# Edges compared once, scattered last tile first, and the layers' meetings rebuilt in a four-layer graph network

## The diff under test

No output changes. Within a group of four tiles, no tile is compared with the tiles in front of it in the group any more; each is compared with itself and those behind it, and a group's tiles are scattered in the order 3, 2, 1, 0, interleaved over four groups, each after the tile behind it has landed. VectorE takes 256, 128, 256 and 256 columns of the four tiles, ScalarE 384 and 256 of the first two. Of the 13 fills of wmat with zeros, four (nine before) are issued ahead of the layers, after the compares of round 24 of 28; the others are cut into pieces spread over windows 1 to 20. Weighing begins in window 21 (15 before), not in the first and last window of a layer. The last group's counts are stored at half the row length. Y of the last four blocks of a layer is written straight into SBUF; three blocks of a layer (two and a part before) are finished in the first window of the next, with their items given by `turns`. The next layer's weights are loaded by the SyncE queue instead of the ScalarE one. The last stage loads counts into a ring of 10 chunks of two blocks instead of 2 chunks of ten.

```diff
-CD = 10
+CD = 2
+RINGD = 10
...
-WZ = 30
-WS = 15
-WEARLY = 9
+WS = 21
+WEARLY = 4
+KEPT = 46
+PACED = [(W, n) for W in range(1, 21) if W % 13 not in (0, 12) for n in range(0, 25, 2)]
...
+def stride(W):
+
+    return 512 if W % NGD < NGD - 1 else 256
...
+    def last_first():
+
+        for j in range(NQ + 3):
+            for s in (3, 2, 1, 0):
+                if 0 <= j - 3 + s < NQ:
+                    yield j - 3 + s, s
...
+    def turns(W):
+
+
+        g = W % NGD
+        if g == 0:
+            return {10 * j + 9: (W, j) for j in range(16)} if W else {}
+        step, n = (12, 16) if g == NGD - 1 else (10, 20)
+        at = {step * j + 9: (W, j - 1) for j in range(1, n)}
+        if g > 1:
+            at[9] = (W - 1, 19)
+        return at
+
+    def block_of(W, t):
+        l, g = divmod(W, NGD)
+        return (NB * l - 3 if g == 0 else NB * l + 4 * (g - 1)) + t // 5
+
+    def blocks_in(l, g):
...
+        sp.wait_ge(S.eqd, TC - 4 * RT)
         for G in range(WEARLY):
             sp.dma_start(wmat[G * 128 * NBW:(G + 1) * 128 * NBW, :].rearrange("(p i) c -> p (i c)", i=NBW)
                          .rearrange("p (k n) -> p k n", n=1024),
@@ -357,16 +426,20 @@
...
+        def weights_in(l, k):
+            for dst, v in layer_weights(l)[k:k + 4]:
+                sp.dma_start(dst, v).then_inc(S.weights_loaded, 16)
+
...
-            for B in range(max(first, first + blocks_of(c) - 3), first + blocks_of(c)):
...
+            n = min(4, KEPT - 4 * c)
+            for B in range(max(first, first + n - 3), first + n):
+                sp.wait_ge(y_st[y_place(B) % 3], 16 * (y_place(B) // 3 + 1))
...
-                sp.dma_start(ring[:, q % RING, :, :],
-                             cmat[g * 6400:(g + 1) * 6400, :].rearrange("(p i) c -> p i c", i=NB)
-                             [:, CH * n:CH * n + CH, :]).then_inc(ring_ld[q % RING], 16)
-                if q >= WZ and (q - WZ) % 2 == 0 and (q - WZ) // 2 < (NGD - WEARLY) * NBW // 2:
-                    G, i = divmod((q - WZ) // 2, NBW // 2)
+                sp.dma_start(ring[:, q % RING, 0:CH * stride(W)], counts_of(cmat, W)[:, CH * n * stride(W):CH * (n + 1) * stride(W)])\
+                    .then_inc(ring_ld[q % RING], 16)
+                if (W, n) in PACED and PACED.index((W, n)) < (NGD - WEARLY) * NBW // 2:
+                    G, i = divmod(PACED.index((W, n)), NBW // 2)
                     G += WEARLY
                     sp.dma_start(wmat[G * 128 * NBW:(G + 1) * 128 * NBW, :].rearrange("(p i) c -> p i c", i=NBW)
                                  [:, 2 * i:2 * i + 2, :], nought[:, :].bitcast(f32).unsqueeze(1).broadcast_to([128, 2, 512]))\
@@ -405,10 +477,13 @@
                 if g == 0 and l > 0:
                     if n % 2 == 0 and n <= 12:
                         y_load(l, 4 + n // 2)
-                    if n == 19:
+                    if n == 16:
                         y_load(l, 11)
-                    if n == 23:
-                        y_load(l, 12)
+                    if n == NCHUNK - 1:
+                        sp.wait_ge(S.h2, NB * l)
+                        weights_in(l, 0)
+                if g == 1 and l > 0 and n < 2:
+                    weights_in(l, 4 + 4 * n)
         for k in range(3):
             sp.wait_ge(h_st[k], stores_of_group(max(W for W in range(WINDOWS) if W % 3 == k)))
...
@@ -452,13 +527,17 @@
...
+            t = 4 * G + s
+            if s == 3 and t % RT == 3:
                 pool.wait_ge(S.idx_ready, t // RT + 1)
-            if t >= 4:
-                pool.wait_ge(scattered[t % 4], 16 * (t // 4))
+            if s < 3:
+                pool.wait_ge(scattered[s + 1], 16 * (G + 1))
+            if G:
+                pool.wait_ge(scattered[s], 16 * G)
             pool.indirect_dma_start(celem, bass.IndirectOffsetOnAxis(ap=idx[:, t:t + 1], axis=0), cnt[:, t:t + 1],
-                                    None).then_inc(scattered[t % 4], 16)
+                                    None).then_inc(scattered[s], 16)
...
-        for q in range(NQ):
-            if q % 4 == 0:
+        for q, s in last_first():
+            if s == 3 and q % 4 == 0:
                 pool.wait_ge(S.w_at_in, 16 * (q // 4 + 1))
                 if q + 4 < NQ:
                     places_in(q // 4 + 1)
-            for s in range(4):
-                pool.wait_ge(S.w_sums, 4 * q + s + 1)
-                if q:
-                    pool.wait_ge(w_sc[s], 16 * q)
-                pool.indirect_dma_start(welem, bass.IndirectOffsetOnAxis(ap=w_at[:, q // 4 % 3, q % 4 * 4 + s:q % 4 * 4 + s + 1], axis=0),
-                                        w_val[:, q % 4, s:s + 1], None).then_inc(w_sc[s], 16)
-            if q + 2 < NQ:
+            if s == 3:
+                pool.wait_ge(S.w_sums, 4 * q + 4)
+            else:
...
         for t in range(TC):
+            r, s = t // RT, t % 4
             if t % RT == 2 and RT <= t < TC - RT:
-                codes(t // RT + 1)
+                codes(r + 1)
             if t % RT == 4 and t >= RT:
-                keep_alike(t // RT - 1)
-            n = 128 * (t % 4 if t % 4 else 1)
-            act.wait_ge(S.dot_a, t + 1)
-            if t >= 4:
-                act.wait_ge(S.eqa, t - 3)
-            act_fn(junk_a[:, t % 4, 0:n], PS[:, 5 + t % 3, 0:n], ACT.Relu, scale=-1.0, bias=one32[:, 0:1],
-                   accum_out=val_a[:, t:t + 1]).then_inc(S.eqa, 1)
+                keep_alike(r - 1)
+            if s < 2:
+                n, at = 128 * (3 - s), 128 + JAT[s] + 128
+                e = by_scalar(t) - 1
+                act.wait_ge(S.dot_a, e + 1)
+                if t % RT == 0 and r >= 2:
+                    act.wait_ge(jm_st[r % 2], 16 * (r // 2))
+                act_fn(junk_d[:, r % 2, t % RT // 4, at:at + n], PS[:, 4 + e % 4, 0:n], ACT.Relu, scale=-1.0,
+                       bias=one32[:, 0:1], accum_out=val_a[:, t:t + 1]).then_inc(S.eqa, 1)
...
+            if b >= KEPT:
+
+                act.wait_ge(S.mdone, NCHUNK * (NGD * (B // NB + 1) - 1) + b // CH + 1)
+                act_fn(Y[0:PB, b, 0, :], hg[0:PB, W % 3, b % 4, :], ACT.Copy, scale=dinv[0:PB, b:b + 1]).then_inc(S.hi, 1)
+                return
...
             if t >= 4:
                 pe.wait_ge(S.eqd, t - 3)
-            at = t - r * RT
+            at, n = t - r * RT, 128 if s == 1 else 256
             mine = code_u[:, k, at * 128:(at + 1) * 128]
 
-            n = 4 - s + (s == 3)
-            nc.tensor.matmul(PS[:, s, 0:n * 128], mine, code_v[:, k, (at + 1) * 128:(at + 1 + n) * 128], start=True,
+            first = at + (s > 0)
+            nc.tensor.matmul(PS[:, s, 0:n], mine, code_v[:, k, first * 128:first * 128 + n], start=True,
                              stop=True).then_inc(S.dot_d, 1)
-            if t >= 3:
-                pe.wait_ge(S.eqa, t - 2)
-            n = s if s else 1
-            nc.tensor.matmul(PS[:, 5 + t % 3, 0:n * 128], mine, code_v[:, k, (at + 1 - n) * 128:(at + 1) * 128],
-                             start=True, stop=True).then_inc(S.dot_a, 1)
+            if s < 2:
+                e, n = by_scalar(t) - 1, 128 * (3 - s)
+                if e >= 4:
+                    pe.wait_ge(S.eqa, e - 3)
+                nc.tensor.matmul(PS[:, 4 + e % 4, 0:n], mine, code_v[:, k, (at + 2) * 128:(at + 2) * 128 + n], start=True,
+                                 stop=True).then_inc(S.dot_a, 1)
...
+                    elif st >= KEPT:
+                        pe.wait_ge(S.hi, NB * (l - 1) + st + 1)
+                        pe.wait_ge(S.lo, NB * (l - 1) + st + 1)
                     elif st % 4 == 0:
                         c = st // 4
-                        pe.wait_ge(y_ld[c % 2], 32 * ((l - 1) * (7, 6)[c % 2] + c // 2 + 1))
+                        pe.wait_ge(y_ld[c % 2], 32 * ((l - 1) * 6 + c // 2 + 1))
...
         for t in range(TC):
-            n = 128 * (4 - t % 4 + (t % 4 == 3))
+            n = 128 if t % 4 == 1 else 256
             dve.wait_ge(S.dot_d, t + 1)
-            r, at = t // RT, JAT[t % 4]
+            r, s = t // RT, t % 4
+            at, m = (0, 0) if s == 0 else (128 + JAT[s], 128)
             if t % RT == 0 and r >= 2:
                 dve.wait_ge(jm_st[r % 2], 16 * (r // 2))
-            v.scalar_tensor_tensor(junk_d[:, r % 2, t % RT // 4, at:at + n], PS[:, t % 4, 0:n], 0.0, mask[:, 0:n], ALU.is_equal, ALU.mult,
+            v.scalar_tensor_tensor(junk_d[:, r % 2, t % RT // 4, at:at + n], PS[:, s, 0:n], 0.0, mask[:, m:m + n], ALU.is_equal, ALU.mult,
                                    accum_out=val_d[:, t:t + 1]).then_inc(S.eqd, 1)
...
+            to = Y[0:PB, b, :, :] if b >= KEPT else yst[0:PB, y_place(B) % 3, :, :]
+            v.scalar_tensor_tensor(to[:, 1, :], h_of(B), dinv[0:PB, b:b + 1], to[:, 0, :].bitcast(f32), ALU.mult,
+                                   ALU.subtract).then_inc(S.lo, 1)
...
-        def weigh_some(W, b):
-            if W >= WS:
-                for _ in range(1 + b % 2):
+        def weigh_some(W):
+
```

(180 more changed lines are left out.)

20 lines of the change are left out of this document (8 added, 12 removed).

## The program it belongs to

```python
def _L0_gnn_ref(x, t, edge_index, ...):                       # D = 128, H = 256, L = 4
    te = silu(t[:, None] @ time_w1 + time_b1) @ time_w2 + time_b2
    h = x @ in_w + in_b + te
    # src, dst: the edges and one loop for each node; norm = dinv[src] * dinv[dst]
    for i in range(L):
        xw = h @ gcn_w[i]
        agg = segment_sum(xw[src] * norm, dst, num_segments=N) + gcn_b[i]
        h = h + agg
        r = silu(_ln(h @ res_w1[i] + res_b1[i], ...))
        r = _ln(r @ res_w2[i] + res_b2[i], ...)
        h = h + r
    return silu(h @ out_w1 + out_b1) @ out_w2 + out_b2
x = _layernorm(x + _L0_gnn_ref(x, ...))
x = _layernorm(x + _L1_gnn_ref(x, W, b, edge_weight, src, dst))   # edges weighted: matrix wmat
x = _layernorm(x + _L2_gnn_ref(x, ...))                           # an MLP on each edge
x = _layernorm(x + _L3_gnn_ref(x, ...))                           # counts again: matrix cmat
```

## The kernel as it stood

| what | before |
|---|---|
| median of 3 runs | 6546.93 us (6545.19 to 6551.9) |
| profiled execution | 6545.36 us, span 6543.6 us |
| TensorE / VectorE / ScalarE / GpSimd busy | 85% / 46% / 41% / 43% |
| mean granted TensorE clock | 0.938 of full speed |
| VectorE compare, L1127 (784 of them), mean | 520 ns |
| ScalarE compare, L509 into junk_a (784), mean | 477 ns |
| GpSimd scatter of counts, L460 (784), mean | 985 ns |
| first and last product of the windows, L928 | 905.1 and 4234.4 us |
| DMA of the program | 1329.62 MB, mean 203 GB/s |

### Its profile

How to read it: one execution, slowest core, us unless ns; L and a number is a source line. 1 busy time by engine, 2 the same in 40 slices (tenths; PEclk the granted TensorE clock), 3 DMA queues, 4 the chain that set the end, 5 groups by cost and what they waited for, 6 DMA issues and landing times. The chain is left out here.

```text
span 6543.6 us, 97048 instructions
## 1 busy us (share of the span) xinstructions
PE 5555.9 (85%) x27353; PEld 4317.3 (66%) x27354; DVE 3039.8 (46%) x11062; ACT 2706.4 (41%) x5299; POOL 2800.0 (43%) x3095
## 2 busy tenths in 40 slices
PE   1888279987889998899988999969998777777698
PEld 1336258876678887788876888744446666666576
DVE  6997224443336665366663665450003333333444
ACT  1892045544445554455544555420003222222565
POOL 2015576666205554255552554000002777777232
PEclk9996579998999999999999999979999999999899
DMA  8989947864757778676787666358995211121266
GB/s 342 418 317 384 369 123 249 259 213 123 196 162 218 216 216 239 194 217 217 219 236 196 198 201 190 117 116 287 311 309 189 53 52 53 52 53 52 86 249 237
DMA packets 590094, 1329.62 MB, mean 203 GB/s; under 512 B 117504, under 2 KB 236235, under 8 KB 556115
## 3 DMA queue, kind: packets, MB, share of 16 engines
q1 hardware_dynamic: 417277, 985.03, 46.0%
q0 software_dynamic: 110464, 192.06, 10.8%
q10 hardware_dynamic: 61958, 147.85, 6.4%
HBM read 902.31 MB, written 423.51 MB: 203 GB/s over the span
## 5 line engine op out<-in xcount | busy, mean ns | idle before, releaser
L928 PE MATMUL PSL<-ringf,Y 125*128 125x500 f32 (+1 forms) x10400 | 2620.1, 396 | 154.2 <-ACT ringf L670 154.2
L928 PEld LDWEIGHTS PSL<-ringf,Y 125*128 125x128 f32 x10400 | 1891.7, 191 | 472.4 <-ACT ringf L670 89.6
L670 ACT CAST ringf<-ring 125x1000 fp32r<-125x1000 f16 (+1 forms) x1300 | 1239.9, 993 | 455.1 <-DMA ring<-cmat 357.8
L499 POOL DMA_INDIRECT wmat<-w_val,w_at x784 | 790.8, 1009 | 1329.4 <-DVE alike_r L1361 1086.7
L460 POOL DMA_INDIRECT cmat<-cnt,idx x784 | 772.2, 985 | 533.7 <-DMA cmat<-cnt,idx 312.5
L1681 POOL DMA_INDIRECT G_late<-table_d,idx_ring_late x832 | 788.0, 947 | 258.0 <-issue 227.6
L1956 PE MATMUL PS<-HR_late,slots_late 125*128 x1664 | 386.0, 314 | 238.0 <-DMA G_late<-table_d,idx_ring_late 227.4
L2203 DVE TENSOR_TENSOR HR_late<-PS,HR_late 125x128 f32 x832 | 242.3, 291 | 674.5 <-PE PS L1966 469.7
L1277 DVE TENSOR_TENSOR ts<-PSL,r_b 125x256 f32<-125x256 f32 x200 | 85.0, 425 | 909.8 <-PE PSL L864 909.8
L1956 PEld LDWEIGHTS PS<-HR_late,slots_late 125*128 125x128 f32 x1664 | 251.3, 190 | 347.7 <-issue 343.4
L509 ACT ACTIVATE zs<-ts,nmr,R 125x256 f32<-125x256 f32 x200 | 120.2, 601 | 704.2 <-DVE nmr L1324 704.2
(11 more groups left out here) (390 smaller groups left out, 8166.9 us busy)
## 6 DMA issues: line engine op xcount, KB each, us to landing
ring<-cmat SPq DMA_DIRECT2D x1300, 256.0 KB
wmat<-z SPq DMA_DIRECT2D x9, 13312.0 KB
A_late<-wmat SPq DMA_DIRECT2D x85, 1024.0 KB, 4.9
HR_late<-wmat SPq DMA_DIRECT2D x84, 1024.0 KB, 4.8
cmat<-z SPq DMA_DIRECT2D x13, 6400.0 KB, 63.9
ring_late<-cmat SPq DMA_DIRECT2D x65, 1280.0 KB
alike<-junk_d ACTq DMA_DIRECT2D x28, 2464.0 KB, 13.4
alike_r<-alike POOLq DMA_DIRECT2D x196, 352.0 KB
```

The costliest lines, as they stand in the source:

```text
L499: pool.indirect_dma_start(welem, bass.IndirectOffsetOnAxis(ap=w_at[:, q // 4 % 3, q % 4 * 4 + s:q % 4 * 4 + s + 1], axis=0), w_val[:, q % ...
L670: nc.scalar.copy(ringf[0:PB, q % RINGF, :, 0:width(W)], ring[0:PB, q % RING, :, 0:width(W)])\
L928: ins = nc.tensor.matmul(PS[:, 2 * (W % 2) + half, 0:width(W)], Y[0:PB, st, piece, half * 128:half * 128 + 128], ringf[0:PB, q % RINGF, st ...
```

## Timing with the edit

The kernel now needs 0.86% less time.

The changed kernel takes 6491.49 us (median; 6481.94 to 6500.94) beside 6546.06 us before: a ratio of 0.9914, interval 0.9902 to 0.9926, so 55 us faster where 175 us were forecast, and outside the range given. The profiled execution has a span of 6492.3 us (6543.6 before).

The account below looks back on a forecast made before the run. Bounds: the embedding's bias add waiting behind zero fills, and layer 0 catching up with GpSimd's scatters; the meetings are short of DMA. Sum: 6547 - 120 - 55 - 10 + 10 = 6372 us, range 6250 to 6470.

Parts of the forecast that it names:

- Layer 0 ends 120 us earlier: Layer 0: of 170 us earlier start about 120 survive, as 784 scatters at about 1.5 us end near 1570 to 1590 us.
- The way feared in the forecast: Scatters within a group: added order stretches one from 1.5 to 1.9 us; kernel about 6665 us; chance of slower 0.06.
- The layers start at 735 us: Ahead of layer 0: cheaper compares (60 to 100 us) and five fills fewer (178 us) move the start from 905 us.
- The meetings give 55 us: Three meetings of layers: halved last-group counts, four blocks kept in SBUF and no weighing save 15 to 20 us each.
- The finer ring gives 10: Last stage: the finer ring of counts saves 10 us.
- A longer tail costs 10: After layer 3: a longer tail costs 10 us.

## Afterwards

### Why the prediction was wrong

The forecast was 6372 us (6250 to 6470): 120 us from an earlier end of layer 0, 55 from the meetings, 10 from the last stage, 10 lost to a longer tail. Faster was right; the size was not.

**The main cause.** Three parts of the change save 122 us of the span: 38 by the end of layer 0, 48 at the meetings of layers, 36 in the last stage. A fourth gives 73 back: weighing, by which the stored results of the compares are multiplied with the edges' weights and scattered into wmat, is taken out of the meetings and begun later. It is now crowded into eight groups of four edge tiles a window, and the windows between the meetings average 61.4 us instead of 59.0 (64.2 in layer 2). That schedule alone, put on the old kernel, makes it 123 us slower (6671 beside 6548 us). With seven groups a window instead of eight, begun three windows earlier, the new kernel takes 6442 instead of 6491 us. The forecast was 120 us too low: 82 us are missing at the end of layer 0, and these 73 had no term in its sum; against them the last stage and the stretch ahead of it came out 35 us better. The forecast saw the weighing leave the meetings and put its cost elsewhere at nothing, without a reason. GpSimd's slack there was to be read before the change: with six groups a window it waited 166 of 500 us for VectorE's sums, in the same stretch of the new kernel 29. What runs out is also the lead of its loads: VectorE waited 3 us for the edges' weights there before and 43 after, and TensorE 0.2 and 31 us for VectorE's next step.

**"Layer 0 ends 120 us earlier"** was mis-sized in its largest term, the chain of 784 element scatters. Its mechanism was right: TensorE starts sooner and then waits for counts, and 27 of the 65 us of the earlier start are lost again in layer 0. With the stored results of the compares laid out in one piece again, the layers started a further 55 us earlier, and layer 0 ended 33 us later, its scatters 34 us later; the kernel's median stayed at 6497 us. But the forecast took 1.5 us a scatter and a first scatter near 390 us in either kernel. Before, the trace has 1243 us for 784 (1.59 us each) from 442 us on; GpSimd's two instructions between 300 and 400 us fill index tables and scatter nothing. After, the scatters start at 384 us and take 1280 us (1.63 each, not faster with fewer fills ahead of the layers), so their end moves by 22 us only. The other 16 of layer 0's 38 us lie between the last scatter and the start of layer 1, 74 us before and 58 after. The new order alone, on the old kernel, adds 48 us to the chain. The way feared in the forecast, 1.9 us a scatter, was right in kind and too large: the order made it 1.65 us instead of 1.59.

**"The layers start at 735 us"** failed in two terms; the start is 840. First, five fills fewer were priced at their 178 us of DMA time, but the one long wait behind them was 109.7 us: from the end of the compares to the layers' start took 368.3 us before (536.8 to 905.1) and 256.4 after (583.5 to 839.9), 111.9 less. No run put the nine fills back alone. Second, the compares were to end 60 to 100 us earlier and ended 46.7 later; 111.9 less 46.7 is the 65.2 measured. One compare on VectorE did fall from 520 to 387 ns, with 224 columns on average instead of 352, but VectorE then waited 160.6 us for the stores of the compares' results (16.1 before). Their source rows were cut from one run of 19,712 bytes a partition into seven of 2816 bytes. Beside the fill of cmat, whose rows are 5120 bytes, they got 10.4 MB through between 200 and 300 us instead of 18.6, and 16.0 MB with the rows whole again, with which the compares ended at 529 us. The Trainium skill, page "DMA: Bandwidth & Descriptors", section "Queues, rings and completion order", says that a DMA engine goes round its queues packet by packet and drains a whole packet before it switches. The trace agrees in the direction alone: the queue with the shorter rows moved less, but the profile counts 3726 packets of it beside 5993 of the other, so equal turns of one such packet each are not shown.

**"The meetings give 55 us"** held: 48.5, although the second window of layers 1 and 2 became 7 us longer, which no run explains. On the old kernel, moving the weighing alone gave 28 us at the meetings; the halved counts and the blocks kept in SBUF were not tried alone.

**"The finer ring gives 10"** was mis-sized: 36 us in the stage, of which putting the old ring back undid 31.5. The forecast gave no working for its 10. The first of the stage's 13 groups became 7.7 us shorter, the other twelve 28 us in all: before, ScalarE's copies waited 107 us for a chunk, 48 times, and GpSimd's 256 us, 56 times, all through the stage; after, 2 and 70 us.

**"A longer tail costs 10"**: the stretch from the last window product to the last stage took 1.1 us more.

### What to carry to other kernels

Work that is moved out of a tight stretch arrives in another: count the slack of every engine that it needs there, the one that issues its loads and scatters as well as the one that computes, and how long ahead of their use the loads are issued. A wait removed is worth the wait, not the work that caused it, and only as far as the next limit downstream; here the chain of scatters took back 27 of the 65 us of the earlier start. Cutting a transfer's rows shorter changes what it gets beside others, even with the same bytes.

### What was not expected of the hardware

In the new kernel VectorE waits for the stores of the compares' results, whether their rows have 2816 or 19,712 bytes (160.6 and 104.3 us). With the short rows that queue moved 10.4 MB between 200 and 300 us and the fill beside it 30.1; with the long ones 16.0 and 25.7, at nearly the same total (406 and 418 GB/s). The new order of scatters, in which three of every four also wait for the tile behind them, cost about 48 us over 784 scatters, 27 of it as issue time, though one scatter stayed at 969 ns. And the order that slowed the chain in layer 0 softened the crowded windows: the thirty between the meetings take 64 us more than before, not 155. In it, the loads of a later group are issued after the first of a group's four scatters and not after the last, and at six groups a window they were issued 12.4 instead of 9.6 us ahead of their use (medians from 2800 to 3300 us). That fits, but the order came with a buffer for the sums twice as deep, which could do the same, and no run separates the two.
